# Cross-attention with expert choice: centred gate weights, Wo transposes among the first folds, and the last block interleaved with the first expert column's token and weight parts

**Profiler page.** One profiled execution on the slowest core, in us unless ns is written; L12 is line 12 of the kernel. 1 busy time (PEld: TensorE's weight loads), 2 busy tenths in 40 slices (PEclk: granted clock), 3 DMA queues, 4 the chain that ended last, 5 costly groups with the idle time before them and its releaser, 6 DMA issues.

```text
span 1727.3 us, 23439 instructions
## 1 busy us (share of the span) xinstructions
PE 1689.9 (98%) x8702; PEld 1439.9 (83%) x8702; DVE 1084.1 (63%) x1988; ACT 823.4 (48%) x1916; POOL 349.1 (20%) x475
## 2 busy tenths in 40 slices
PE   7999999799999999999999999999999999999997
PEld 7799999777888888888888888888888888888886
DVE  4355688577776665766676667656655765575563
ACT  3478777543333334444454445444544544454441
POOL 2133333300113031400070006001600250031002
PEclk9899999899999999999999999999999999999999
DMA  3133345242434252521161116112511341132003
GB/s 128 50 123 106 138 149 194 98 134 98 122 118 130 95 146 98 133 87 49 50 135 61 49 51 145 60 63 62 134 50 49 74 122 50 49 80 67 25 1 49
DMA packets 76661, 156.38 MB, mean 91 GB/s; under 512 B 4453, under 2 KB 5633, under 8 KB 76553
## 3 DMA queue, kind: packets, MB, share of 16 engines
q1 hardware_dynamic: 62217, 121.38, 20.5%
q0 software_dynamic: 14336, 33.56, 9.9%
HBM read 121.37 MB, written 33.55 MB: 90 GB/s over the span
## 4 chain that ended last, share of the span: by engine, by line
PE 96%; DVE 2%; ACT 1%; issue 0%; DMA 0%; POOL 0%; SPq 0%; DVEq 0%; ACTq 0%
PE ps L1945 10%; PE ps L1944 10%; PE ps L1946 10%; PE ps L1923 9%; PE ps L1922 9%; PE ps L1924 9%; PE ps L1099 4%; PE ps L1103 4%; PE ps L1101 4%; PE ps L1837 4%; PE ps L1838 3%; PE ps L1839 3%; PE ps L1824 3%; PE ps L1825 3%; PE ps L1826 3%; PE ps L1881 1%
## 5 line engine op out<-in xcount | busy, mean ns | idle before, releaser
L1944 PE MATMUL ps<-v2h,hhS 128*128 128x512 f32 x768 | 300.5, 391 | 0.0
L1946 PE MATMUL ps<-v2h,hlS 128*128 128x512 f32 x768 | 298.9, 389 | 0.0
L1945 PE MATMUL ps<-v2l,hhS 128*128 128x512 f32 x768 | 298.9, 389 | 0.0
L1922 PE MATMUL ps<-Th,Wh 128*128 128x512 f32 x672 | 261.4, 389 | 0.0
L1923 PE MATMUL ps<-Tl,Wh 128*128 128x512 f32 x672 | 261.4, 389 | 0.0
L1924 PE MATMUL ps<-Th,Wl 128*128 128x512 f32 x672 | 261.4, 389 | 0.0
L1377 POOL DMA_INDIRECT out_dram<-YS,tok_idx x48 | 81.1, 1689 | 805.6 <-DVE YS L1731 797.2
L1497 ACT ACTIVATE v2h<-w_raw 128x512 fp32r<-128x512 f32 x96 | 57.5, 623 | 308.6 <-PE ps L1946 308.6
L1731 DVE SCALAR_TENSOR_TENSOR YS<-ps,tok_gate,YS 128x512 f32<-128x512 f32 x144 | 106.8, 750 | 132.1 <-PE ps L1946 132.1
L1946 PEld LDWEIGHTS ps<-v2h,hlS 128*128 128x128 f32 x768 | 144.1, 188 | 30.0
L1944 PEld LDWEIGHTS ps<-v2h,hhS 128*128 128x128 f32 x768 | 144.2, 188 | 29.5
(11 more groups left out here) (245 smaller groups left out, 3580.9 us busy)
## 6 DMA issues: line engine op xcount, KB each, us to landing
w_raw<-in_L_ffn_w_dram SPq DMA_DIRECT2D x80, 1024.0 KB, 5.5
XB<-in_x_dram SPq DMA_DIRECT2D x16, 512.0 KB, 4.1
XR<-in_x_dram SPq DMA_DIRECT2D x16, 512.0 KB, 6.2
out_dram<-X SPq DMA_DIRECT2D x16, 512.0 KB, 4.9
xn_rows<-XN SPq DMA_DIRECT2D x16, 512.0 KB, 5.2
w_raw<-in_L_xattn_Wq_dram SPq DMA_DIRECT2D x1, 1024.0 KB, 8.4
wo_sb<-in_L_xattn_Wo_dram SPq DMA_DIRECT2D x2, 512.0 KB, 9.7
w_raw<-in_L_xattn_Wk_dram SPq DMA_DIRECT2D x1, 768.0 KB, 5.4
```

The lines of the kernel that those rows point to most:

```text
L1922: nc.tensor.matmul(ps[:, bank, :], wh, th, start=(idx in OPENS and k == 0), stop=False, **go_on)
L1944: nc.tensor.matmul(ps[:, bank, :], th, wh, start=(t == 0), stop=False)
L1945: nc.tensor.matmul(ps[:, bank, :], th, wl, start=False, stop=False)
L1946: last = nc.tensor.matmul(ps[:, bank, :], tl, wh, start=False, stop=(t == GF - 1))
```

**Old kernel.**

| what | us |
|---|---|
| median of three | 1730.43 |
| lowest, highest | 1727.31, 1730.91 |
| the profiled execution: its own time | 1729.0 |
| the profiled execution: its span | 1727.3 |
| TensorE matmuls busy in the span | 1689.9 (98%) |
| VectorE busy | 1084.1 (63%) |
| ScalarE busy | 823.4 (48%) |
| GpSimd busy | 349.1 (20%) |

**Computes.**

```python
# x (2, 2048, 512), ctx (2, 77, 384); 8 heads of 64; 8 experts of 512 -> 2048 -> 512
def attention(x, ctx, Wq, Wk, Wv, Wo, bo):
    q, k, v = heads(x @ Wq), heads(ctx @ Wk), heads(ctx @ Wv)
    attn = softmax(einsum('bihd,bjhd->bhij', q, k) * 64 ** -0.5)
    return merge(einsum('bhij,bjhd->bihd', attn, v)) @ Wo + bo

def ffn(x, gate_w, w1, w2):
    probs = softmax(einsum('ntd,ed->nte', x, gate_w))
    g, m = top_k(probs.transpose(0, 2, 1), 512)         # each expert chooses 512 tokens
    h = gelu(einsum('nekd,edf->nekf', x[batch, m], w1)) # exact gelu
    h = einsum('nekf,efd->nekd', h, w2)
    return zeros_like(x).at[batch, m].add(g[..., None] * h)

x = x + attention(layernorm(x), ctx_768, Wq, Wk, Wv, Wo, bo)
x = x + ffn(layernorm(x), gate_w, w1, w2)
```

**Patch.**

- The mean of each gate row is taken off the gate weights on VectorE before anything uses them. With that the sums, the means in the ring and the GpSimd operations that corrected the logits are gone, as are the matmuls with `before_f` and the bias matmuls; the bias' part of the gate comes from a product and a reduction on VectorE over a copy of bo on 8 partitions, put on a diagonal and added by the fold's first matmul, which now contracts over 8 rows instead of 1.
- The folds of kind A use three pairs of PSUM banks in turn instead of four. The transposes of Wo, their copies and the gate terms, which stood among the first scores, stand among the A folds. The first two B folds no longer wait for the second exponential of block 0.
- Step 15: the second `pe_before` and the places, rows, values, one-hot and look-up of column 0 are moved forward; the transposes of the last block's probabilities are put into the middle of its second output tile (with buffers of their own, `last_pTh` and `last_pTl`).
- Step 16: the splitting of the first two slots' weights (in buffers of their own, `first_w1h` and others) and of column 0's tokens, with their transposes, stands in this step and not behind it. The last gate scores, the last gate exponential and the values of columns 1 to 7 are moved ahead of slot 0; the one-hot and the finding of column 1 go from slots 1 and 3 to slots 4 and 6.

```diff
         def pe_setup(pe):
...
-            for w, arrived, bank in ((wk_sb, d_wk, 2), (wv_sb, d_wv, 4)):
+            for w, arrived, bank in ((wk_sb, d_wk, 2), (wv_sb, d_wv, 2)):
                 pe.wait_ge(arrived, 16)
+                if w is wv_sb:
+                    pe.wait_ge(e_kv, 1)
...
+            terms = pe_gate_terms()
             for n in range(NA):
                 if n == 2:
                     pe.wait_ge(e_kv, 2)
-                pe_fold(pe, n)
+                if n == 6:
+                    pe.wait_ge(e_woT, KD)
+                pe_fold(pe, n, terms if n >= 6 else None)
+                if n in (1, 3):
+                    if n == 1:
+                        pe.wait_ge(v_xTl, 1)
+                        pe.wait_ge(d_wo, 32)
+                    else:
+                        pe.wait_ge(e_woT, 2)
+                    for c in (n - 1, n):
+                        for k in range(KD):
+                            d0 = k * P + k // 2 * GC
+                            last = nc.tensor.transpose(ps[:, 6 + c % 2, k * P:(k + 1) * P],
+                                                       wo_sb[:, c, d0:d0 + P], ident[:])
+                    last.then_inc(p_woT, 1)
+            for last in terms:
+                pass
+            last.then_inc(p_wog, 1)
...
         def dve_setup(dve):
...
+            dve.wait_ge(d_gw, 32)
+            nc.vector.tensor_reduce(gw_sum[:], gw_sb[:], AX.X, ALU.add).then_inc(e_gsum, 1)
+            dve.wait_ge(e_gsum, 1)
+            nc.vector.tensor_scalar(gw_mean[:], gw_sum[:], 1.0 / D, None, ALU.mult).then_inc(e_gmean, 1)
+            dve.wait_ge(e_gmean, 1)
+            nc.vector.tensor_scalar(gw_sb[:], gw_sb[:], gw_mean[:], None, ALU.subtract).then_inc(e_gcen, 1)
...
+            nc.vector.tensor_tensor(bo_b, bo_b, gw_sb[:], ALU.mult).then_inc(e_gbo, 1)
+            dve.wait_ge(e_gbo, 1)
+            nc.vector.tensor_reduce(bo_gate[:], bo_b, AX.X, ALU.add).then_inc(e_gbo, 1)
...
         def act_attention(act):
...
                 if has(i):
                     exp(i, 0, u)
+                if at(i, NBLK):
+                    for n in range(2):
+                        act_weights(act, n)
+                    for k in range(KD):
+                        act_token_chunk(act, 0, k, k)
...
         def dve_attention(dve):
...
+                if at(i, NBLK):
+                    dve_x1(dve, i - 2, 1, u, None, None)
+                    for n in range(2):
+                        dve_weights(dve, n)
...
+                if at(i, CHOICE + 1):
+                    dve_vals(0, 0, 1)
...
                 if at(i, CHOICE + 1):
-                    dve_rows(dve, 0)
-                if has(i - 2):
+                    dve_one_hot(0)
+                if has(i - 2) and not at(i, NBLK):
                     dve_gate(dve, i - 2)
+                if at(i, CHOICE + 1):
+                    dve_found(dve, 0, 0)
...
-                if at(i, CHOICE + 1):
-                    dve_vals(0, 0, 1)
-                    dve_one_hot(0)
-                    dve_found(dve, 0, BANK[0])
+                if at(i, NBLK):
+                    for k in range(KD):
+                        dve_token_chunk(dve, 0, k, k)
+                    dve_gate(dve, i - 2)
...
             dve_x1(dve, NBLK - 1, 1, (NBLK - 1) % 2, None, None)
+            dve_gate_scores(dve, NBLK - 1)
+            dve_vals(0, E // 2, E)
...
         def pe_attention(pe):
...
                 if at(i, 0):
+                    pe.wait_ge(e_lo, NA)
                     pe.wait_ge(e_wog, 1)
-                    pe.wait_ge(a_exp, 2)
+                    pe.wait_ge(e_gdiag, 1)
+                    pe.wait_ge(d_bo, 32)
                     for n in range(NA, len(folds)):
+                        if n == NA + 2:
+                            pe.wait_ge(a_exp, 2)
                         pe_fold(pe, n)
+                if at(i, CHOICE + 1):
+                    pe.wait_ge(a_exp, 2 * i + 1)
+                    pe_lookup(pe, 0, 0)
+                if at(i, NBLK):
+                    for k in range(KD):
+                        pe_token_chunk(pe, 0, k, k)
...
                             pe_before(pe, 0, 0)
+                        if at(i, NBLK - 1):
+                            probs_T(i + 1, has)
 
                     out_tile(i, 1, between)
-                    if at(i, CHOICE + 1):
-                        pe.wait_ge(a_exp, 2 * i + 2)
-                        pe.wait_ge(s_vals, 1)
-                        pe_lookup(pe, 0, BANK[0])
...
-        HOT_AT = {1: 1, **{m: HOTS[m - 2] for m in range(2, len(LOOKUPS))}}
-        FOUND_AT = {1: 3, **{m: q + 1 for m, q in HOT_AT.items() if m > 1}}
+        HOT_AT = {1: 4, **{m: HOTS[m - 2] for m in range(2, len(LOOKUPS))}}
+        FOUND_AT = {1: 6, **{m: q + 1 for m, q in HOT_AT.items() if m > 1}}
```

More of the change, by code:

```diff
@@ L96, in xattn_expert_choice @@
         minus_c = fixed("minus_c", [P, TPB])
-        bo_row = put("bo_row", 173920, [1, 2 * OC])
-        head0 = put("head0", 169472, [1, P])
+        bo_m = put("bo_m", 173920, [E, 2 * OC])
+        head0 = put("head0", 169472, [E, P])
         gwT = fixed("gwT", [P, KD, E])
@@ L159, in xattn_expert_choice @@
         woT = put("woT", 10240, [P, KD, D])
-        boT = put("boT", 173888, [P, KD])
+        bo_b = w1_raw[0:E, 0, 0, :]
         ctxT = put("ctxT", 172032, [P, KC, B, J])
@@ L231, in sp_setup @@
                              ).then_inc(d_wo, 16)
-                sp.dma_start(bo_row[:, h * OC:h * OC + D // 2],
+            sp.wait_ge(g_bo, 1)
+            for h in range(2):
+                sp.dma_start(bo_m[0:1, h * OC:h * OC + D // 2],
                              bo[h * (D // 2):(h + 1) * (D // 2)].unsqueeze(0)).then_inc(d_bo, 16)
@@ L293, in pe_setup @@
                 if w is wk_sb:
+                    pe.wait_ge(e_gcen, 1)
+                    for c in range(KD):
+                        last = nc.tensor.transpose(ps[:, 1, c * E:(c + 1) * E], gw_sb[:, c * P:(c + 1) * P],
+                                                   ident[0:E, 0:E])
+                    last.then_inc(p_gwT, 1)
                     pe.wait_ge(a_xn, 1)
@@ L310, in pe_setup, with pe_fold @@
                     pe.wait_ge(e_kv, 2)
-                pe_fold(pe, n)
-        def pe_fold(pe, n):
+                if n == 6:
[16 more added lines that the diff above has]
+            last.then_inc(p_wog, 1)
+        def pe_fold(pe, n, terms=None):
             kind, b, c = folds[n]
-            if kind == "A" and n >= 4:
-                pe.wait_ge(e_lo, n - 3)
-            if kind == "B" and n >= NA + 3:
+            if n not in (0, 1, 2, NA, NA + 1, NA + 2):
                 pe.wait_ge(e_lo, n - 2)
@@ L321, in pe_fold @@
                 for t in range(KD):
-                    last = nc.tensor.matmul(ps[:, 2 * (n % 4) + t // 2, (t % 2) * PAIR:(t % 2 + 1) * PAIR],
+                    last = nc.tensor.matmul(ps[:, fold_bank(n) + t // 2, (t % 2) * PAIR:(t % 2 + 1) * PAIR],
                                             wqT[:, t, c * P:(c + 1) * P], kx[:, b, t, :], start=True, stop=True)
+                    if terms:
+                        next(terms)
             else:
@@ L329, in pe_fold @@
                     if c == 0:
-                        nc.tensor.matmul(dst, head0[:], bo_row[:, d0:d0 + OC], start=True, stop=False)
+                        nc.tensor.matmul(dst, head0[:], bo_m[:, d0:d0 + OC], start=True, stop=False)
                     for t in ts:
@@ L393, in dve_setup @@
                     dve_xTl(dve, 0)
+                    dve.wait_ge(e_gw, B)
+                    for b in range(B):
+                        nc.vector.tensor_tensor(gate_cols(AL, b), gate_w_cols(), gate_cols(AH, b).bitcast(F32),
+                                                ALU.subtract).then_inc(e_gwl, 1)
                     for t in range(1, KD, 2):
@@ L414, in xattn_expert_choice @@
         glog = put("glog", 170176, [P, TPB, E])
[L415 to L420, removed]
+        ring = [put(f"ring{i}", 170400 + 96 * i, [P, 3, TPB]) for i in range(2)]
+        one_c = put("one_c", 170656, [P, 2, TPB])
         FIRST, LAST = -1, NBLK
@@ L880, in step @@
                 if has(i - 1):
+                    pTh, _ = probs_at(i)
                     act.wait_ge(p_tails, i)
@@ L958, in dve_x1 @@
                                            op0=ALU.mult, op1=ALU.add, accum_out=sum2[:, t:t + 1]).then_inc(v_x1, 1)
+            if t == 0 and at(n, NBLK - 1):
+                dve.wait_ge(v_gsub, n)
             nc.vector.tensor_tensor(glog[:, t].rearrange("p (h e) -> p h e", h=2), gate_out_at(t),
@@ L1072, in pe_gate_terms, with three @@
                 for k in range(KD):
-                    yield nc.tensor.matmul(ps[:, 4, c * E:(c + 1) * E], woT[:, c, k * P:(k + 1) * P], gwT[:, k, :],
+                    yield nc.tensor.matmul(ps[:, 6, c * E:(c + 1) * E], woT[:, c, k * P:(k + 1) * P], gwT[:, k, :],
                                            start=(k == 0), stop=(k == KD - 1))
-            for k in range(KD):
```

(74 more changed lines are left out.)

253 lines of the change are left out of this document (102 added, 151 removed).

**Forecast.** The prediction took TensorE as gapless at full clock in loop and experts, so only the end of the set-up (8 us) and the passage (12 us) could gain: 1730.4 - 20 = 1710.4 us, expected 1710 us, between 1700 and 1721 us.

**Outcome.** Change in run time: -1.6%.

| what | before | after |
|---|---|---|
| median, us | 1728.87 (4 runs) | 1701.10 (4 runs) |
| lowest, highest, us | 1725.77, 1730.91 | 1698.76, 1702.99 |
| the profiled execution, us | 1729.0 | 1698.76 |
| its span, us | 1727.3 | 1697.0 |
| its mean granted clock | 0.986 | 0.998 |

The ratio is 0.9842 (95% interval 0.983 to 0.9854): 27.8 us less by the medians. The profiled execution of after is the fastest of its four, at a mean granted clock of 0.998; the other three have 0.996 to 0.997 and took 1.7 to 4.2 us longer. So the two profiles stand 30.3 us apart, and the profile after shows the change at its best.

What follows compares the result with a forecast made beforehand.

Steps and rivals of the forecast that it cites:

- the two places: End of the set-up and passage from the last blocks to the experts: forecast to gain 8 us and 12 us.
- Only the two seams can gain: Loop and experts, about 80 to 305 us and from 370 us: TensorE busy at full clock, so they can't become faster.
- The set-up, forecast at 8 of 10.9 us: From 35 to 65 us: 2.5 us of TensorE idle time plus 8.4 us of slower clock; 8 us put to the change.
- the deleted matmuls: Set-up: with the weights centred, the bias and sum matmuls go; no separate size given.
- The freed B folds: Set-up: two B folds no longer wait for the exponential; part of the 8 us, no separate size given.
- The passage, forecast at 12 of 26.6 us: From 300 to 370 us: 14.7 us of TensorE idle time plus 11.9 us of slower clock; 12 us taken as gain.
- The three waits that the forecast named: Passage: 6.4 us before the first expert matmul should go almost whole, 3.7 us (count) and 2.1 us (one-hot) mostly.
- most of the 5.8 us: Passage: the waits of 3.7 us for a count and 2.1 us for the one-hot should go for the most part.
- half of its cost: Passage, 300 to 370 us: half of the 11.9 us that the clock of 0.83 costs should go with the waits.
- The way to the other side: Token transposes wait for the gather, ScalarE and VectorE are filled, set-up clock stays slow: 1734 us; slower given 0.02.

**Why the prediction came out as it did.**

The kernel went from 1728.87 to 1701.10 us, ratio 0.9842. The forecast was 1710 us with a range from 1700 to 1721 us: the direction and the two places were right, and the gain of 27.8 us was under-sized at 20 us, so that the time lies only 1.1 us above the low end of the range. Two things were sized wrong, and they are judged below: how much of the clock's cost comes back, and what the waits of the passage add up to.

**The main cause.** The change closes TensorE's gaps at the two seams of the kernel, the end of the set-up and the passage to the experts, and takes narrow matmuls from among the first scores; with that the stretches of half clock go, and they are the larger part of the gain. Of the 30.3 us between the two profiles, 16.7 us are half clock that is gone (33.3 us of busy time at 0.5 before, none after until TensorE's work is done), 11.9 us are idle time of TensorE (26.1 us before, 14.2 us after), and 1.7 us are the rest, counted as work. This is the changed kernel's fastest execution; the other three, at a mean clock of 0.996 to 0.997 where it has 0.998, keep some half clock. With the set-up's order alone put back into the changed kernel it took 1709.6 us, 8.3 us more; with the passage alone put back 1717.2 us, 15.4 us more. The two make 23.7 us of the 27.3 us that the ratio is worth. The 3.6 us left agree with the 3.8 us that the set-up without its new order still gains over the kernel before.

**Only the two seams can gain: right.** The 1343 us of experts behind slot 7 took 1343.09 us before and 1343.07 us after. The steps between took 227.71 and 226.85 us, and these 0.9 us belong to that one execution: with only the place of column 1's one-hot put back, which comes after the steps, they took 227.62 us.

**The set-up, forecast at 8 of 10.9 us: under-sized.** It gave 12.7 us. Half clock gave 7.6 us (15.2 us of busy time at 0.5), idle time 2.7 us (11.5 to 8.8 us) and the rest, counted as work, 2.4 us. The forecast took a part of the clock's cost where all of it went, and it named the deleted matmuls but put no time to them and to the work around them. That the gate terms' place matters was forecast for the wrong reason: as an order that hides them behind the folds. With the gate terms (16 matmuls of 8 columns) alone moved back among the scores the kernel took 1707.8 us, and TensorE, without any idle time from 36 to 64 us, ran 13.7 us of it at half clock. In the kernel before the fall at 43.0 us comes behind the same terms (38.4 to 42.8 us), with TensorE busy from 38.2 us on. The busy share of a window would not have told this; the granted clock beside it does. The freed B folds were judged rightly: with their wait for the exponential put back the kernel took 1706.5 us, 5.5 us more, for 2.4 us of added wait and a fall of the clock behind it (its profile holds a second fall, ahead of the wait, so that the 5.5 us aren't the wait's alone).

**The passage, forecast at 12 of 26.6 us: under-sized.** From the start of step 15 to the up product of slot 7 (a slot is one up and one down product of an expert) it gave 16.7 us: 83.15 us before, 66.42 us after. The three waits that the forecast named went as it said: the 6.4 us before the first expert matmul are gone, the count's 3.7 us became 0.2 us, and the 2.1 us for the one-hot are gone. It left out a fourth, 2.4 us for the low part of the last probabilities' transposes, which became 0.6 us. In their place came 2.5 us for a Gelu in slot 2 and 1.5 us for the gather. Idle time gave 9.3 us. The terms as the forecast named them (the 6.4 us almost whole, most of the 5.8 us, half of the 11.9 us) add up to an estimated 16 us; it took 12 and so held some 4 us back for new waits, which is what they came to. The missed step is the clock: "half of its cost" was all of it in this profile, 18.2 us of busy time at 0.5, which is 9.1 us where half of 11.9 us had been taken. That the moved parts together are the cause is shown by putting them back (15.4 us); of the single parts only the place of column 1's one-hot was put back alone, 2.2 us more, within the spread of the runs.

**How the clock's cost was read: over-counted.** The forecast multiplied a stretch's length by what its mean clock lacks to 1, 0.17 x 70 = 11.9 us in the passage. A part of a slow stretch in which TensorE is idle does no work at either clock, so the cost is counted as the busy time at half clock, halved: 9.1 us there, 7.6 us and not 8.4 us in the set-up. The two sums were a little smaller than forecast, and much more of them came back.

**The way to the other side** was token transposes waiting for the gather in front of two output tiles as long as the old wait. They waited 1.5 us, against 6.4 us before the first expert matmul, and ScalarE, filled as it said, cost 2.5 us before the up product of slot 2. So the way was real, at 4.0 us and not the full price. It also touches the clock: in each of the four profiles that keep the new passage and put back something else, one stretch of half clock of 3.4 us begins at most 1.2 us after one of these two waits. The profile of the changed kernel has none there; what its other executions have is open.

**That the clock is a cost of its own** was tested on the kernel before: with 50 useless transposes in its 6.4 us wait the first expert matmul came no earlier, 40.85 us after the start of step 15 as without them, the clock of the 10 us around it was 1.00 instead of 0.66, and the kernel took 1726.4 us against 1728.3 us, ratio 0.999 (0.9981 to 0.9999). The Trainium skill says of the clock, in "TensorE: Matmul & The Clock Gate", Part 1: The HAM clock gate (the "warmup" mystery), that "the default state is throttled, and activity releases the throttle"; the traces agree, with 0.5 granted over the last 8 us of both kernels, when TensorE has no more work, and 1.00 in place of 0.66 where the wait was filled. The Trainium skill also warns, in "Trainium Kernel Development and Optimization", Performance Expectations, that matmul busy time is a bad metric for how close a kernel is to the roofline, as matmuls are pipelined; the trace agrees so far as 98% of the span is busy both before and after 30.3 us went away.

**What to carry to other kernels.**

Before costing a change at a seam, read idle time and granted clock stretch by stretch, and count the clock as half of the busy time at 0.5; if the change closes the gaps ahead of a fall, most or all of the slow stretch can go, and one part put back can bring most of it again (the gate terms alone brought 13.7 of 17.1 us). Matmuls of few columns between wide ones can bring the clock down although the busy share is full, so look at the clock and not at the busy share when placing them. Here it paid to put the work that the next stage needs (first weights, first tokens) into the last step of the stage before; look then for what it delays, as the Gelu of slot 2 here, 2.5 us. Compare medians beside profiles: the profile of the changed kernel is its fastest execution, 2.3 us below the median.

**What the runs showed that was not expected.**

- The clock fell while TensorE showed no idle time: with the gate terms of 8 columns between scores of 312 columns it went to 0.5 at 40.1 us, and TensorE's last gap, of 0.65 us, had ended at 31.1 us. With the wait for the exponential put back instead, it fell for 3.4 us at 35.0 us, right behind the same terms among the folds, after almost 20 us (from 15.5 us on) without any gap. That it is their few columns and not another trait of these matmuls that counts wasn't tried.
- Idle time of 2.4 us within 4 us was followed by half clock of 3.4 us. The kernel with this wait was 5.5 us slower than without it, more than the wait is long; its profile holds this fall and the one at 35.0 us.
- The same program varies with it: with the gate terms put back, one run took 1702.5 us at a mean clock of 0.996 and three took 1707.4 to 1708.2 us at 0.993. The changed kernel's own four runs lie at 0.996 to 0.998, so that some of them presumably still have a short slow stretch, and its profile, the fastest, shows none until TensorE's work is done.
